# One group of projections moved between the two scores of a TensorE step

**Profile.** The page is one execution under the profiler, slowest core; times in us unless marked ns, Lnnn a source line. Parts: engine busy times, 40 slices in busy tenths (PEclk is TensorE's granted clock), DMA queues, the critical chain, the costliest instruction groups (busy, mean ns, idle before and its releaser), DMA issues.

```text
span 1064.2 us, 36675 instructions
## 1 busy us (share of the span) xinstructions
PE 984.4 (93%) x15619; PEld 706.3 (66%) x15619; DVE 796.6 (75%) x2442; ACT 586.1 (55%) x1556; POOL 202.9 (19%) x129
## 2 busy tenths in 40 slices
PE   2999999999999999999999999999989896579998
PEld 2787776776767667766766666777666673355786
DVE  5444468877887677777787877888799959955896
ACT  4165455565566456646665555555566634424774
POOL 6211110110111011111111101111010000001497
PEclk9899999999999899999999999999999985569999
DMA  8111121112112011211130012102200109270392
GB/s 206 42 42 38 20 57 42 42 17 58 42 41 60 14 42 42 62 13 42 41 72 26 18 49 64 41 2 57 57 32 13 23 4 349 75 232 1 121 351 71
DMA packets 83715, 69.75 MB, mean 66 GB/s; under 512 B 55376, under 2 KB 73696, under 8 KB 79968
## 3 DMA queue, kind: packets, MB, share of 16 engines
q1 hardware_dynamic: 83552, 67.42, 21.6%
HBM read 67.14 MB, written 0.26 MB: 63 GB/s over the span
## 4 chain that ended last, share of the span: by engine, by line
PE 78%; DVE 9%; issue 5%; POOL 4%; ACT 2%; DMA 1%; SPq 1%; POOLq 0%; DVEq 0%; ACTq 0%
PE bank_k L461 13%; PE bank_k L456 12%; PE bank_v L456 12%; PE bank_v L461 12%; PE bank_o L521 9%; PE bank_s L488 7%; PE bank_t L488 5%; POOL expert_lo L914 4%; DVE prob L965 3%; PE bank_s L702 2%; DVE probT L977 1%; PE bank_a L499 1%; DMA raw<-in_ctx_rest 1%; PE bank_t L480 1%; ACT prob L777 1%
## 5 line engine op out<-in xcount | busy, mean ns | idle before, releaser
L777 ACT ACTIVATE prob<-prob,neg_max 128x384 f32<-128x384 f32 (+2 forms) x576 | 329.8, 576 | 89.5 <-DVE neg_max L993 89.0
L965 DVE CUSTOM_DVE_ANT_0 prob<-bank_s,mask_sb,neg_max 128x384 f32<-128x384 f32 (+2 forms) x288 | 153.3, 569 | 187.4 <-PE bank_t L488 78.7
L977 DVE STREAM_TRANSPOSE probT<-prob 128x384 f32<-128x384 f32 (+2 forms) x576 | 260.2, 509 | 2.2
L890 POOL TENSOR_TENSOR c_lo<-raw,c_hi 128x512 fp32r<-128x512 f32 (+1 forms) x100 | 128.8, 1290 | 690.3 <-ACT c_hi L741 690.3
L965 DVE CUSTOM_DVE_ANT_0 prob<-bank_t,mask_sb,neg_max 128x384 f32<-128x384 f32 (+2 forms) x288 | 155.3, 577 | 0.9 <-PE bank_t L480 0.9
L521 PEld LDWEIGHTS bank_o<-probT,v_ring 128*32 128x32 f32 x6272 | 100.4, 116 | 65.5 <-issue 42.8
L488 PE MATMUL bank_t<-k_ring,q_sb 32*32 32x384 f32 (+1 forms) x2048 | 143.6, 501 | 0.1
L521 PE MATMUL bank_o<-probT,v_ring 128*32 128x64 f32 x6272 | 113.7, 230 | 26.8 <-DVE probT L977 14.2
L488 PE MATMUL bank_s<-k_ring,q_sb 32*32 32x384 f32 (+1 forms) x2048 | 117.8, 500 | 6.9 <-DVE nm_raw L965 5.8
L777 ACT ACTIVATION_READ_ACCUMULATOR prob<-prob,neg_max 128x1 f32 x576 | 109.1, 189 | 0.0
L456 PE MATMUL bank_k<-c_hi,wk_hi 128*128 128x512 f32 (+1 forms) x200 | 80.3, 401 | 20.7 <-POOL wk_lo L897 18.6
(11 more groups left out here) (233 smaller groups left out, 1587.4 us busy)
## 6 DMA issues: line engine op xcount, KB each, us to landing
raw<-in_ctx_rest SPq DMA_DIRECT2D x24, 1024.0 KB, 5.4
expert<-in_wg SPq DMA_DIRECT2D x16, 512.0 KB, 5.5
expert<-in_wu SPq DMA_DIRECT2D x16, 512.0 KB, 6.5
expert<-in_wd SPq DMA_DIRECT2D x16, 512.0 KB, 7.7
mask_sb<-in_mask SPq DMA_DIRECT2D x112, 48.0 KB, 2.6
wk_nat<-in_wkT SPq DMA_DIRECT2D x1, 1024.0 KB, 9.4
wq_nat<-in_wq SPq DMA_DIRECT2D x4, 256.0 KB, 9.4
wv_nat<-in_wvT SPq DMA_DIRECT2D x1, 1024.0 KB, 13.8
```

Of the source, the lines that this page charges most:

```text
L777: nc.scalar.activation(held, held, ACT.Exp, bias=neg_max[s % 2][:, n:n + 1], scale=-1.0, accum_out=row_sum[s % 2][:, n:n + 1]).then_inc(pr ...
L890: nc.gpsimd.tensor_tensor(c_lo[c % 2][:, cc, 0:w], raw[c % 2][:, cc, 0:w], c_hi[c % 2][:, cc, 0:w].bitcast(F32), ALU.subtract)\
L965: nc.vector.tensor_tensor_reduce(out=prob[u % PROB_SLOTS][:, r, 0:w], in0=ps_head[r][:, 0:w], in1=mask_sb[:, t, 0:w], scale=-1.0, scalar=n ...
L977: nc.vector.transpose(probT[p % 2][:, r, 0:tiles_of(s), Q * (u % 2):Q * (u % 2 + 1)], prob[u % PROB_SLOTS][:, r, 0:cols_of(s)] .rearrange( ...
```

**Starting point.**

| what | value |
|---|---|
| time, median of 3 runs (lowest to highest) | 1065.59 us (1059.91 to 1071.83) |
| the profiled execution's own time | 1065.94 us |
| its span | 1064.2 us |
| PE busy | 984.4 us (93%) |
| DVE busy | 796.6 us (75%) |
| ACT busy | 586.1 us (55%) |
| POOL busy | 202.9 us (19%) |
| the chain that ended last, by engine | PE 78%, DVE 9%, issue 5%, POOL 4% |

**Reference program.**

```python
# x: 128 x 512, ctx: 12544 x 512, mask: 128 x 12544
q = _w8a8_linear(layernorm(x), wq, bq)           # 16 heads x 32
k = ctx @ wk.T + bk
v = ctx @ wv.T + bv
scores = einsum('bhnd,bhld->bhnl', q, k) * inv_sqrt_d + mask
attn = softmax(scores, axis=-1)                  # over all 12544 keys
o = einsum('bhnl,bhld->bhnd', attn, v)
x = x + _w8a8_linear(o, wo, bo)
# then x + gated linear attention(layernorm(x)), then x + experts(layernorm(x))
```

**Modification.** In each step of TensorE's loop over pairs, the first of the step's projection groups is computed after the first unit's scores and ahead of the second unit's; `apply`, which stood between the two scores, follows the second, and the remaining groups follow as before. The lists of the other engines stay as they are.

```diff
                 score(2 * p)
                 if p % PAIRS == 0 and p > 0:
                     turn_factor(p // PAIRS - 1)
+                for n in todo[0:1]:
+                    project(n, 0)
+                    project(n, 1)
+                score(2 * p + 1)
                 if p >= 2:
                     apply(p - 2)
-                score(2 * p + 1)
                 if p == WO_STEP + 3:
                     pe.wait_ge(wo_scale_ready, 1)
                     pe.wait_ge(wo_ready, 1)
@@
                     turn_weight(wo_q, ("v",), (0, 1)).then_inc(wo_turned, 1)
-                for n in todo:
+                for n in todo[1:]:
                     project(n, 0)
                     project(n, 1)
```

**Effect.** Run time went down by 4.1%.

| what | before | after |
|---|---|---|
| median, same runs (lowest to highest) | 1067.16 us (1059.91 to 1071.83) | 1022.77 us (1020.89 to 1022.92) |
| ratio, with its 95% interval | | 0.9587 (0.9557 to 0.9617) |
| the profiled execution's own time and span | 1065.94, 1064.2 us | 1022.92, 1021.2 us |
| blocks 1 to 6 (48 pairs) | 615.8 us | 582.7 us |
| block 7 | 86.5 us | 80.9 us |

The change takes 4.1% off. The blocks are read from the starts of their first scores in the two traces; 33.1 of the 43.0 us of span come from blocks 1 to 6, 5.6 from block 7, 2.5 from what comes before block 1, 0.2 from block 8 and 1.6 from what follows. Within blocks 1 to 6, the six first pairs of the blocks went from 90.7 to 82.3 us together and the other 42 pairs from 525.1 to 500.4: 8.4 and 24.7 us.

A forecast was written before the change was run, and what follows sets the result against it. TensorE's chain of waits was taken to set the pace in blocks 1 to 6. Removing 37 us, giving back 5 and 5, and adding 4 made a gain of 31 us: 1035 us, between 1023 and 1052.

The forecast's parts named there:

- Removed wait: Second unit's scores in blocks 1 to 6: masking wait covered by a projection group, 48 x 0.78 = 37 us removed.
- The start of a projection group after `apply`: TensorE in each pair: a new start of a group behind apply may cost 0.1 us, 5 us in all.
- The moved group that opens a chunk: Once per block the moved group waits for GpSimd's low part: 0.8 us, 5 us in all.
- The eviction of an earlier group: Previous pair's second group, needed by the moved group: evicted at 516.02, wanted at 517.2, so no wait.
- The starts of blocks and block 0: Block 0, with half-wide scores, and the block boundaries: may bring 4 us.
- Block 7: Block 7 is set by VectorE, so the change brings nothing there.
- The 10.35 us: VectorE's work in a pair: 10.35 us, under the new pair time of 11.65 us.
- The way to the other side: VectorE's work and the exponentials and eviction behind it form a loop not under 12.4 us; time about 1070 us.

**Why the prediction was right in kind and too small in size.**

The prediction was 1035 us with a range of 1023 to 1052; measured were 1022.77 us, at the very edge of its lower end. The forecast gain was 31 us; the measured one is 43.0 us between the two traces, 44 between the medians.

The main cause of the measured outcome: TensorE's second scores of a pair no longer wait for VectorE to mask the first unit's heads. Before, only `apply`'s 1.49 us covered the masking, and the second scores took 1.64 us instead of 0.86; with a projection group of 2.94 us in between they take 0.86. A typical pair of blocks 1 to 6 fell from 12.37 to 11.82 us, in the 42 pairs that don't open a block 42 x 0.55 = 23 us. Three runs back this. With `apply` moved behind the second scores and nothing between the scores the kernel took 1147.5 us, and with only half of the group between them 1061.5 us; in both, the second scores ended 3.98 to 3.99 us after the first ones began, as in the kernel before. With the whole group between them and `apply` left ahead of the second scores, the typical pair was the 11.8 us of the change.

The second part, 8.4 us, lies in the first pairs of the six blocks, where the second scores didn't wait before. There TensorE stopped for 1.6 to 2.3 us in four blocks in the middle of `apply`, which followed 128 small matmuls for the block's factors; in blocks 1 to 6 such stops in `apply` fell from 8.3 to 0.9 us. The run with half of the group between the scores shows that this comes from the order and not from the cover: its first pairs took 81.3 us together, where the kernel before took 90.7 and the changed one 82.3, although its other pairs were slower than before. The rest of the 43.0 us is 1.6 us more in the 42 pairs, 5.6 in block 7, 2.5 ahead of block 1 and 1.8 from block 8 on.

Point by point:

- Removed wait, forecast 48 x 0.78 = 37 us: right in place, and in size for a typical pair, but not in the number of pairs. At the start of a block the factors' matmuls and `apply` together covered the masks already, and the second scores took 0.86 to 0.88 us in four of six blocks. It is 42 pairs, 33 us.
- The start of a projection group after `apply`, put at 0.1 us (5 us in all): it is 0.23 us (2.95 against 2.72 us), some 10 us in all. This term was too small by half. The matmuls of `apply` use the array in tiles of 128 x 32, those of a group use the whole array. The Trainium skill ("TensorEngine Tiling (Array Packing)", section "Key Properties") says that a change of the tiling mode drains TensorE; the trace agrees in so far as a group behind tiled matmuls takes 2.94 to 2.95 us. It doesn't single the switch out: in the kernel before, a group that followed full matmuls, but opened a chunk just as its low half was ready, took 2.94 us too, and 2.72 with the subtraction made thin.
- The moved group that opens a chunk and waits for the context's low half, forecast 5 us: 4.0 us in six blocks, right.
- The eviction of an earlier group that the moved group needs was forecast to come in time. It did: a typical pair runs from scores to scores without a gap in TensorE's chain.
- The starts of blocks and block 0, forecast 4 us without a mechanism: too small. The first pairs of blocks 1 to 6 gained 8.4 us, as told above, and what comes before block 1 gained 2.5. One of the six blocks, the third, took 106.3 us before, where the next took 101.8: TensorE stopped for 2.3 us at its start and then ran at half clock for some 7 us (granted clock 0.97 over the block). That stretch may be partly chance; no run isolates it.
- Block 7, said to be set by VectorE and to bring nothing: this is the step that failed. It fell from 86.5 to 80.9 us. TensorE did wait there for VectorE's transposes, four times and 4.9 us in all, but not for VectorE's own work alone: three of the waits (1.0 to 1.1 us each) ended 2.0 us behind the end of a small copy that GpSimd's subtraction had held for a microsecond. In the changed kernel no copy is held and none of these waits is left. The 10.35 us that the prediction took as VectorE's work in a pair held such a copy too; the same number of instructions takes 9.35 us without it. With GpSimd's subtraction made thin in the old order, block 7 fell by 3.0 us and the kernel took 1059.7 us. The other 2.6 us of the block were not isolated: with half of the group between the scores no copy was held either, and the block took 87.8 us. Why the subtractions moved off the copies isn't isolated, as it happened in every changed order.
- The way to the other side, a loop through VectorE and ScalarE that can't go under 12.4 us: refuted by the pair of 11.82 us.

What the prediction didn't price at all is that with the group between the scores `apply` must go behind the second scores for this order to pay in full. With the group between the scores but `apply` still ahead of the second ones the kernel took 1045.4 us, 22.6 us more than the change, although its typical pair was the same 11.8 us. The loss lies in the first and the third pair of a block: the moved group waits some 1.85 us for the context's low half in each block instead of 0.56 in most (7.1 us more in all), the factors are waited for in five blocks (4.9 us), and eight stretches at half clock (1.2 GHz for 2.4) follow, some 1.5 us each. That the low half is late because the second scores are is argued, not shown. So the total is a gain of 20 us with the group alone and of about 43 with both, while `apply`'s move alone loses 83 us. The parts don't add up, and none is "the" share of `apply`.

**What to carry to other kernels.**

When two pieces of work on one engine share banks, with another engine's work on the first in between, compare the time of that work with what covers it: a cover of 1.6 us bought nothing over one of 1.5 us here, one of 2.94 us took away the whole wait. Count the periods in which the wait really stands: here it was missing at the start of each block. A total that doesn't move can hide a loss in the typical periods and a gain of the same size in the rare ones. A busy time read from one period may hold another engine's hold-ups; read two periods of different content before calling an engine the limit. And when a piece is moved forward, look at the rare periods in which it needs something fresh, since the typical period doesn't show them.

**What the runs showed of the hardware.**

- Copies of 32 x 8 elements on VectorE, 0.16 us each, took up to 1.26 us when a GpSimd subtraction of 128 x 512 ran; with subtractions of 0.22 us the longest copy was 0.21 us.
- With the group between the scores and `apply` ahead of the second ones, a wait of TensorE of 1.85 us, and in some blocks one of 0.97 us, was followed by some 3 us at half clock (granted clock 0.63 to 0.66 over 4.6 us). It wasn't so every time: at one of the six chunk openings the clock stayed at 1.00 after the same wait. The two rows are such an opening and the one without (columns as in the rows above, the clock behind the busy times):

```profile
570.90:575.50 4.60, 4.60 (x20) 3.40 (x24) 2.23 (x6) 2.65 (x9) 0.00 (x0) 0.63 0.30 128
```

```profile
370.40:375.00 4.60, 4.58 (x124) 3.74 (x140) 2.27 (x6) 3.38 (x10) 0.00 (x0) 1.00 0.32 132
```

- In runs of many small matmuls (128 for the factors of a block, then the 96 of `apply`) TensorE stopped in mid-run, with nothing waited for:

```profile
556.57 1.14 PE L521 MATMUL bank_o<-probT,v_ring 128*32 128x64 f32 x65
559.28 0.65 PE L521 MATMUL bank_o<-probT,v_ring 128*32 128x64 f32 x31 [1.57 <-issue]
```

These stops, some 11 us in blocks 1 to 6 of the kernel before, were 4.5 us with the second scores between the two runs of matmuls, 0.1 us with half a group and 1.8 us with a whole one. The six traces have 37 stops of over 0.5 us with no releaser between 140 and 940 us, and each ended 1.2 to 1.6 us after a packet of the instruction queue (q8: 122 packets, 2.00 MB in the execution) had landed; here the packet landed at 557.89. That fits a TensorE that had run out of fetched instructions; no run tests it.
